# The router logits of the attention stage in two halves, in two following units

### What is the reference?

```python
def ffn(x, Wg, bg, W1, b1, W2, b2):          # 8 experts, top 2
    logits = xf @ Wg + bg
    probs = jax.nn.softmax(logits, axis=-1)
    w, idx = jax.lax.top_k(probs, 2)
    w = w / jnp.sum(w, axis=-1, keepdims=True)
    comb = jnp.sum(jax.nn.one_hot(idx, E) * w[..., None], axis=1)
    h = jax.nn.relu(jnp.einsum('nd,edh->enh', xf, W1) + b1[:, None, :])
    y = jnp.einsum('enh,ehd->end', h, W2) + b2[:, None, :]
    return jnp.einsum('end,ne->nd', y, comb).reshape(Bb, Ss, D)

def attn(x):                                  # per head: Q = K = V
    x_centered = xh - jnp.mean(xh, axis=1, keepdims=True)
    corr = jax.nn.softmax(jnp.einsum('bthd,bThd->bhtT', x_centered, x_centered), axis=-1)
    return jnp.einsum('bhtT,bThd->bthd', corr, xh)

x = x + 0.5 * ffn(layernorm(x), ...)
x = x + attn(layernorm(x))
x = x + 0.5 * ffn(layernorm(x), ...)
```

### What does the change do?

`route_logits` takes the halves that it is to make. For a late route the first two of the four matmuls are issued in unit 2 of group 2, where all four were, and the other two in unit 3, behind the score matmuls of that unit. The semaphore `r_logits`, for which VectorE's copy of the logits waits, is raised behind the second half. All else, VectorE's order too, is unchanged.

```diff
-        def route_logits(pe, q):
+        def route_logits(pe, q, halves=(0, 1)):
 
             pe.wait_ge(sm["r_xnT"], q + 1)
-            for j in range(J):
+            for j in range(J // 2 * halves[0], J // 2 * (halves[-1] + 1)):
                 ins = nc.tensor.matmul(logits_ps[:, j, :], xnT[:, j * P:(j + 1) * P], WG[:, 0:E], start=True, stop=True)
-            ins.then_inc(sm["r_logits"], 1)
+            if halves[-1] == 1:
+                ins.then_inc(sm["r_logits"], 1)
...
                     if k == 2 and hg == 2 and job is not None and late(s):
                         pe.wait_ge(sm["a_operands"], g + 2)
-                        route_logits(pe, job)
+                        route_logits(pe, job, (0,))
+                    if k == 3 and hg == 2 and job is not None and late(s):
+                        route_logits(pe, job, (1,))
                     if k == 4 and g % SIDES == 0 and g > a:
                         if hg == 2 and job is not None and late(s):
                             pe.wait_ge(sm["r_lg"], job + 1)
```

### Where does the old version spend its time?

The page is one execution under the profiler, slowest core; times in us unless marked ns, Lnnn a source line. Parts: engine busy times, 40 slices in busy tenths (PEclk is TensorE's granted clock), DMA queues, the critical chain, the costliest instruction groups (busy, mean ns, idle before and its releaser), DMA issues.

```text
span 1016.6 us, 20328 instructions
## 1 busy us (share of the span) xinstructions
PE 967.8 (95%) x6512; PEld 546.8 (54%) x6512; DVE 787.5 (77%) x2255; ACT 833.3 (82%) x1194; POOL 528.5 (52%) x623
## 2 busy tenths in 40 slices
PE   7899999999999999999999999999899999999995
PEld 5687777633323388872332333332488883247773
DVE  5799999967676799876777777777688774469996
ACT  4655554499999988889999999999899888976653
POOL 5546777754434504435776667776200005666775
PEclk7999999999999999999999999999999999999999
DMA  6454332000034234530111111171244431243453
GB/s 186 147 177 133 103 105 104 17 17 20 20 86 121 56 114 153 163 132 24 35 35 37 35 38 37 37 201 37 86 139 145 143 114 58 63 136 112 134 167 114
DMA packets 59821, 96.15 MB, mean 95 GB/s; under 512 B 9179, under 2 KB 30403, under 8 KB 59715
## 3 DMA queue, kind: packets, MB, share of 16 engines
q1 hardware_dynamic: 47568, 71.50, 21.7%
q0 software_dynamic: 10752, 22.04, 7.3%
q10 hardware_dynamic: 1396, 1.31, 0.4%
HBM read 56.36 MB, written 38.45 MB: 93 GB/s over the span
## 4 chain that ended last, share of the span: by engine, by line
PE 52%; ACT 21%; issue 12%; DVE 7%; POOL 3%; DMA 2%; SPq 1%; ACTq 0%; POOLq 0%; DVEq 0%
ACT probs L2005 13%; PE ps L1745 7%; ACT sums L2005 7%; PE ps L1730 3%; PE ps L719 3%; PE ps L735 3%; PE ps L721 3%; PE ps L720 3%; PE ps L740 3%; PE ps L1362 3%; PE ps L736 3%; PE ps L1363 3%; PE ps L1364 3%; PE ps L1348 2%; PE ps L1374 2%
## 5 line engine op out<-in xcount | busy, mean ns | idle before, releaser
L2005 ACT ACTIVATE probs<-ps 128x1024 f32<-128x1024 f32 x344 | 338.1, 1153 | 7.9 <-PE ps L1730 7.6
L1673 POOL DMA_INDIRECT sorted<-xn,slot x168 | 169.7, 1010 | 181.5 <-ACT probs L2005 65.3
L1685 POOL DMA_INDIRECT found<-tiles,home x168 | 166.0, 988 | 185.2 <-ACT sums L2005 127.0
L1745 PE MATMUL ps<-probs,value 128*32 128x512 f32 x1376 | 183.3, 604 | 2.8 <-ACT probs L2005 1.4
L2005 ACT ACTIVATE sums<-ps 128x1024 f32<-128x1024 f32 x168 | 176.1, 1156 | 1.5 <-PE ps L1730 1.4
L1175 ACT ACTIVATE high<-ps 128x512 fp32r<-128x512 f32 x176 | 101.6, 593 | 69.4 <-PE ps L721 67.4
L1730 PE MATMUL ps<-shared 32*128 32x512 f16 x1024 | 143.1, 384 | 8.3 <-ACT probs L2005 2.2
L994 DVE SCALAR_TENSOR_TENSOR low<-ps,high 128x512 fp32r<-128x512 f32 x176 | 112.9, 682 | 8.4 <-ACT high L1175 8.1
L1730 PEld LDWEIGHTS ps<-shared 32*128 32x128 f16 x1024 | 38.6, 91 | 141.8 <-ACT probs L2005 75.1
L1251 POOL TENSOR_TENSOR sums<-sums 128x512 f32<-128x512 f32 x59 | 76.7, 1300 | 60.6 <-DVE sums L1026 48.7
L1745 PE MATMUL ps<-sums,value 128*32 128x512 f32 x672 | 89.5, 604 | 0.1
(11 more groups left out here) (202 smaller groups left out, 1867.3 us busy)
## 6 DMA issues: line engine op xcount, KB each, us to landing
found<-sorted SPq DMA_DIRECT2D x56, 256.0 KB, 2.6
tiles<-sums SPq DMA_DIRECT2D x56, 256.0 KB
probs<-gates SPq DMA_DIRECT2D x24, 512.0 KB, 4.1
wide<-gates SPq DMA_DIRECT2D x20, 512.0 KB, 4.4
sorted<-zeros SPq DMA_DIRECT2D x16, 512.0 KB
out<-X SPq DMA_DIRECT2D x15, 256.0 KB, 2.5
sorted<-xn,slot POOLq DMA_INDIRECT x168
found<-tiles,home POOLq DMA_INDIRECT x168
```

The costliest lines, as they stand in the source:

```text
L1673: nc.gpsimd.indirect_dma_start(sorted_rows[group_of(q)], bass.IndirectOffsetOnAxis(ap=slot[:, q % XNS, k, j:j + 1], axis=0), xn[:, rows_sl ...
L1685: nc.gpsimd.indirect_dma_start(found[:, q % 2, k, j, :], None, tile_rows[group_of(q)], bass.IndirectOffsetOnAxis(ap=home[:, q, k, j:j + 1] ...
L1745: ins = nc.tensor.matmul(ps[q * W:(q + 1) * W, MIX, :], value[:, s % 2, sd, j, m, q, :], ring[ring_at(g * UNITS + 2 * j + q // 2)][:, q % ...
L2005: nc.scalar.activation(ring[ring_at(n)], ps[:, score_banks(n), :], ACT.Exp, scale=SCORE).then_inc(sm["a_probs"], 1)
```

### How long did it take before?

| | |
|---|---|
| median of 3 runs | 1019.42 us |
| the profiled execution, its time | 1018.38 us |
| its span in the trace | 1016.6 us |
| PE busy (TensorE matmuls) | 967.8 us, 95% |
| ACT busy (ScalarE) | 833.3 us, 82% |
| DVE busy (VectorE) | 787.5 us, 77% |
| from 420 to 696 us, of 276.00 us: PE, ACT, DVE busy | 269.72, 267.05, 206.63 us |

### What did the forecast say?

ScalarE's exponentials were taken to set the pace, TensorE nearly as full. About 2.1 us won at the logits was to be lost again behind the head transposes, net 8 x 0.15, some 1 us slower: 1020.3 us, range 1016.5 to 1024.0 us.

### Faster or slower?

New time over old: 1.004, so close to no change.

The kernel after took 1022.66 us (median of 14 runs, 1019.44 to 1025.30), the kernel before 1018.85 us (median of 14 runs, 1016.25 to 1020.87): 3.8 us more, a ratio of 1.004 with a 95% interval of 1.0026 to 1.0053. The profiled execution of the kernel after took 1019.91 us, its span is 1018.1 us.

A forecast was written before the change was run, and what follows sets the result against it.

The forecast's parts named there:

- No change to speak of, 1 us slower: Whole kernel: 1020.3 us forecast, some 1 us slower, which no run can tell; chance of staying within 0.5% 0.82.
- the logits end 0.3 to 0.5 us later: Late routes: the second half stands behind a pair of score matmuls, so the logits end 0.3 to 0.5 us later.
- way to clearly slower: Unabsorbed delay leaves TensorE behind into the next group: 0.8 us a route, 6.4 us, 1025.8 us; slower by over 0.5%: 0.12.
- one more turn from small tiles to the whole array: TensorE at the second logits half: one more change and back, counted within the 0.3 to 0.5 us later end.
- 2.1 us are to be won at the logits: Unit 3 scores come earlier, removing ScalarE's late start there: 8 x 0.27, about 2.1 us, the most to win.
- ScalarE setting the pace: Between the two runs of tiles: ScalarE's exponentials set the pace, with TensorE nearly as full.
- the later logits reach the head transposes of group 3 through VectorE: VectorE has no gap from its logits copy to the write of `wide`, so the 0.3 to 0.5 us arrives whole.
- the slack behind the head transposes: Group 3, between the scores' end and the second exponential near 687.48 us: one or two tenths of a us.
- The sum: Over 8 late routes: win lost again with 0.2 to 0.3 us more, yet summed as 8 x 0.15, some 1 us.

### Why was the prediction right or wrong?

**The main cause.** TensorE is the engine behind schedule where the logits stand, and the split made its work 0.40 us longer a route. The two logits matmuls that now stand between the scores of units 3 and 4 (the two score matmuls that TensorE issues in each unit) keep these two pairs from running side by side on different rows of the array: with nothing between them the four matmuls took 0.33 us up to the next mix, and each pair by itself takes 0.32 us. That is 0.3 us, and the logits in two pieces are 0.1 us longer than in one (2 x 0.54 us against 0.99 us). The scores of unit 5 come 0.41 us later, ScalarE's eight waits for scores, one a route, go from 2.2 to 6.0 us in all, and the eight sequences with late routes take 243.3 us instead of 240.0 us. When VectorE's copy of the logits was moved out of the way in the changed kernel, this stretch stayed at 243.2 us. When the score pairs were kept together as well, it was 240.8 us and the time 1017.60 us against 1018.10 us, no difference that can be measured.

**No change to speak of, 1 us slower: the side was right, the size wrong.** The forecast was 1020.3 us in a range of 1016.5 to 1024.0 us, and no change beyond 0.5%. Measured were 1022.66 us, inside the range and 0.4% above the kernel before. But the loss is real (interval 1.0026 to 1.0053) and three to four times the forecast 1 us. That it fell inside the range is due to the width of the range: the 1 us was the balance of a win that does not exist and a loss on a path that does not set the time.

**That the logits end 0.3 to 0.5 us later: right.** VectorE's copy starts 2.51 us behind the mix instead of 2.09 us, 0.42 us later. Of this, 0.32 us are the score pair that now stands ahead of the second half, and 0.1 us the logits in two pieces.

**What was left out: TensorE's own order becomes longer by the same 0.4 us.** The prediction followed the later logits to VectorE alone and put nothing on the scores that TensorE issues behind them; only its way to clearly slower, 0.8 us a route, had TensorE behind. Measured were 0.40 us from the logits to the next mix. The prediction spoke of one more turn from small tiles to the whole array, but that turn by itself is not the cost. With the second half of the logits behind the scores of unit 4, so both halves around the score pairs and the turn there too, TensorE was only 0.09 us longer. With all four logits in unit 3, so the whole array used once, it was 0.31 us longer. What costs is that the pairs stand apart. The Trainium skill (TensorEngine Tiling (Array Packing), Key Properties) states both rules: tiles work independently and in parallel, and a change of the tiling mode drains TensorE. This case's traces agree with the first, by 0.33 us for four score matmuls against 0.32 us for two. Of the second they bound the price in one place: a second use of the whole array, with the logits halved, cost 0.09 us. What part of a lone pair's 0.32 us is such a change, no run here separates.

**That 2.1 us are to be won at the logits: this step failed.** The wait of 0.26 us at unit 3 did vanish, as forecast. But it was no loss that stood by itself: it was where TensorE's lateness first reached ScalarE. In the kernel before, the exponential that reads the scores of unit 5 already started at 683.77 us, 0.04 us after these scores ended (683.34 + 0.39), so every tenth that TensorE is later there is a tenth for ScalarE. After the split TensorE was 0.41 us later, and ScalarE, no longer held up at unit 3, waits 0.74 us two exponentials further on. The chain of waits showed it beforehand: from 673.4 us up to the scores at 681.9 us it ran on TensorE without a break. In such a stretch an earlier piece wins nothing so long as the sum of the pieces is not shorter. The changed kernel with the pairs kept together and VectorE out of the way shows it: the wait at unit 3 is gone there too, TensorE is 0.1 us longer, and the route is 0.10 us longer, not 0.26 us shorter. The prediction began with ScalarE setting the pace; by the same chain that does not hold here.

**That the later logits reach the head transposes of group 3 through VectorE: the path is there, but it does not set the loss.** An additional operation of 0.46 us on VectorE alone, TensorE's order untouched, made the eight sequences 242.1 us instead of 240.0 us. And with the score pairs kept together but VectorE as late as in the changed kernel, the head transposes waited 0.44 us for VectorE, and the eight sequences took 242.4 us. In the changed kernel both paths are late by nearly the same, 0.41 us (scores of unit 5) and 0.36 us (VectorE's last write ahead of the head transposes, 685.97 - 679.15 against 685.91 - 679.45 us), and the loss is the larger, not the sum. TensorE's comes first.

**That the slack behind the head transposes is one or two tenths: too much.** VectorE's last write 0.33 us later came out as exponentials 0.27 us later, so it is below 0.1 us. The trace had it already: the prediction divided the 1.96 us of two exponentials by two and put the start of the second at 687.48 us, but their records overlap. From 686.50 us to the third at 688.31 us the starts are 0.91 us apart, which puts the second at 687.40 us, 0.05 us behind the end of its scores (687.35 us).

**The sum took less than its own terms.** The text said that the win is lost again with 0.2 to 0.3 us more, and then took 8 x 0.15 us. With 0.25 us it would have been 2 us; with the measured 0.41 us it is 3.3 us.

**The strongest way to slower, 0.8 us a route,** did not come: the delay was paid once, 0.41 us, and every further route began with no more behind it.

### What carries over to other kernels?

Before a block is split to let something through earlier, look at whether the chain of waits runs unbroken on the engine that the block is on. If it does, only the engine's own total counts, and a small wait that vanishes at the split comes back further on. Look also at which small matmuls run side by side: work for the whole array put between two pairs of them makes the second pair cost its own time again, here 0.3 us, while using the whole array a second time cost at most 0.1 us. And where two engines are late by the same cause, take each delay away by itself and then both: here the loss was the larger of the two, and removing only one (243.3 to 242.4 us) showed little.

### What was not expected of the hardware?

Two pairs of score matmuls of 512 columns cost 0.33 us together and 0.32 us each when separated, so the second pair is nearly free only when it follows directly. Two f32 logits matmuls of 8 columns cost 0.54 us and four 0.99 us; using the whole array a second time, with the logits halved, cost only 0.09 us in all.
